# Gate and up projections of 8 of 24 feed-forward chunks moved into the attention stage, with one rehearsal that orders every engine

**Profiler page.** How to read it: one execution, slowest core, us unless ns; L and a number is a source line. 1 busy time by engine, 2 the same in 40 slices (tenths; PEclk the granted TensorE clock), 3 DMA queues, 4 the chain that set the end, 5 groups by cost and what they waited for, 6 DMA issues and landing times.

```text
span 2332.5 us, 46416 instructions; the slowest of 8 cores (2321.6 to 2332.5 us)
## 1 busy us (share of the span) xinstructions
PE 2219.2 (95%) x16281; PEld 1101.8 (47%) x16384; DVE 1034.4 (44%) x2097; ACT 1234.2 (53%) x1441; POOL 106.4 (5%) x199
## 2 busy tenths in 40 slices
PE   4989999999999999998989999999999999999998
PEld 3654455555545555444434444444444444444444
DVE  6865656757576585866521221321222132131322
ACT  5779899998989989898981011110111111011110
POOL 0010000010000001000000000100000010000000
PEclk9999999999999999999999999999999999999999
DMA  9341021130221303000217565565656556565553
GB/s 265 97 79 29 13 40 31 31 65 13 38 47 27 51 13 59 15 8 9 64 57 226 153 208 152 172 187 149 211 142 217 154 157 202 152 207 149 174 152 103
DMA packets 117308, 251.64 MB, mean 108 GB/s; under 512 B 14688, under 2 KB 25568, under 8 KB 114784
## 3 DMA queue, kind: packets, MB, share of 16 engines
q1 hardware_dynamic: 101376, 181.03, 26.6%
q0 software_dynamic: 15712, 67.65, 12.5%
HBM read 250.72 MB, written 44.04 MB: 126 GB/s over the span
## 4 chain that ended last, share of the span: by engine, by line
PE 86%; ACT 4%; issue 4%; DVE 4%; DMA 2%; SPq 0%; DVEq 0%; ACTq 0%; POOLq 0%
PE CC L559 19%; PE SS L705 14%; PE FF L559 12%; PE SS L640 9%; PE SS L719 7%; PE FF L719 7%; PE CC L705 7%; PE FF L705 7%; ACT PR L786 4%; PE SS L732 2%; PE CC L732 2%; DMA VT<-x 1%; DMA lnx<-wsc 1%; DVE nrm L828 1%; PE SS L582 1%
## 5 line engine op out<-in xcount | busy, mean ns | idle before, releaser
L786 ACT ACTIVATE PR<-SS 128x1024 bf16<-128x1024 f32 (+1 forms) x1088 | 1013.3, 1003 | 98.8 <-PE SS L640 91.2
L559 PE MATMUL CC<-PR,VT 64*128 64x512 bf16 (+3 forms) x3456 | 490.1, 360 | 23.2 <-PE CC L559 14.7
L640 PE MATMUL SS<-QK 64*128 64x512 bf16 (+3 forms) x2304 | 421.8, 360 | 16.1 <-ACT PR L786 11.9
L705 PE MATMUL SS<-xnT,lnx 128*128 128x512 bf16 x1506 | 337.9, 379 | 3.8 <-DMA lnx<-wsc 2.2
L559 PE MATMUL FF<-xnT,wqk 64*128 64x512 bf16 x1824 | 293.9, 376 | 7.8 <-PE FF L559 3.2
L559 PEld LDWEIGHTS CC<-PR,VT 64*128 64x128 bf16 x3456 | 179.1, 94 | 172.2 <-issue 97.0
L705 PEld LDWEIGHTS SS<-xnT,lnx 128*128 128x128 bf16 x1536 | 150.1, 98 | 184.2 <-issue 3.6
L719 PE MATMUL SS<-lnx,QK 128*128 128x512 bf16 x754 | 225.4, 379 | 0.7
L719 PE MATMUL FF<-lnx,QK 128*128 128x512 bf16 x753 | 225.2, 379 | 0.8
L640 PEld LDWEIGHTS SS<-QK 64*128 64x128 bf16 x2304 | 135.1, 94 | 182.0 <-issue 125.3
L809 ACT ACTIVATE rsc<-FF 128x512 bf16<-128x512 f32 x32 | 17.4, 594 | 374.1 <-PE FF L719 374.1
(11 more groups left out here) (100 smaller groups left out, 1745.0 us busy)
## 6 DMA issues: line engine op xcount, KB each, us to landing
lnx<-wsc SPq DMA_DIRECT2D x576, 256.0 KB, 2.7
wsc<-wf_l POOLq DMA_DIRECT2D x72, 256.0 KB, 3.8
VT<-x POOLq DMA_DIRECT2D x32, 512.0 KB, 9.2
out<-VT POOLq DMA_DIRECT2D x56, 256.0 KB, 3.3
ctx_d<-cbs SPq DMA_DIRECT2D x64, 128.0 KB, 1.9
PR<-x SPq DMA_DIRECT2D x12, 512.0 KB, 10.3
lnx<-x SPq DMA_DIRECT2D x9, 512.0 KB, 9.2
VT<-x SPq DMA_DIRECT2D x9, 512.0 KB, 10.7
```

Source lines behind the costliest of these rows:

```text
L559: return pe.matmul(out, w[r], x[r], start=start, stop=stop, skip_group_check=True, tile_position=(64 * h, 0))
L640: mm = pe.matmul(Sl[(s + 1) % 2][:, h * 512 + off:h * 512 + off + w], Ks[g % 2][64 * h:64 * h + 64, j * 128:(j + 1) * 128], q[64 * h:64 * ...
L705: mm = pe.matmul(b, W[n % NW][:, d * 128:(d + 1) * 128], xnT3[:, d, t * 512:(t + 1) * 512], start=(d == 0), stop=(d == NDC - 1), skip_grou ...
L786: act.activation(P3[s % 10][:, :, 0:w], Sl3[s % 2][:, :, 0:w], AF.Exp, scale=0.125).then_inc(s_exp, 1)
```

**Old kernel.**

| | before |
|---|---|
| time, median of 3 runs | 2334.94 us (2334.84 to 2335.87) |
| span of the profiled execution, slowest core | 2332.5 us (its cores 2321.6 to 2332.5) |
| TensorE busy | 2219.2 us (95%) |
| ScalarE busy | 1234.2 us (53%) |
| VectorE busy | 1034.4 us (44%) |
| chain that ended last, by engine | PE 86%; ACT 4%; issue 4%; DVE 4%; DMA 2% |
| mean granted TensorE clock, core 4 | 0.996 |

**Computes.**

```python
def _L0_attn_ref(x, Wq, bq, Wk, bk, Wv, bv, Wo, bo):     # 16 heads of 64, causal
    q = x @ Wq.T + bq; k = x @ Wk.T + bk; v = x @ Wv.T + bv
    q = _apply_rope(q); k = _apply_rope(k)
    scores = jnp.einsum('bhqd,bhkd->bhqk', q, k) / jnp.sqrt(jnp.float32(D_K))
    scores = jnp.where(causal, scores, -jnp.inf)
    attn = _my_softmax(scores, axis=-1)
    ctx = jnp.einsum('bhqk,bhkd->bhqd', attn, v)
    return ctx @ Wo.T + bo

def _L0_ffn_ref(x, w_gate, w_up, w_down):                # HIDDEN = 3072, weights are int32 / 127
    gate = jnp.einsum('bsd,hd->bsh', x, wg)
    up = jnp.einsum('bsd,hd->bsh', x, wu)
    h = jax.nn.silu(gate) * up
    return jnp.einsum('bsh,dh->bsd', h, wd)

x = L0_attn_x                                            # (8, 4096, 1024) float32
xn = _layernorm(x, axis=-1)
s = _L0_attn_ref(xn, ...)
g = _silu(_L0_ffn_ref(xn, ...))
x = x + s * g
```

**Patch.** Gate and up of hidden chunks 0 to 7 (NF = 8) for all 8 token blocks become 64 more filler units (kind G) in the attention stage, of 16 items like a unit of kind P and with the array in halves. Their silu is built from a tanh on ScalarE and two operations on VectorE: (tanh(gate/254) + 1) * gate, then times up/254. The products go to memory (hid_d) and are loaded again per token block in the last stage, which has 16 chunks left for gate and up. The weights of the moved chunks are converted by the DMA straight into on-chip memory that held the fourth V buffer; there are three V buffers now, two buffer pairs for the context's sums, and 56 instead of 72 weight tiles in wsc. The plan of the attention stage is replaced by one rehearsal in ticks of 24 ns that gives each of TensorE, ScalarE and VectorE its order; TensorE takes late context pieces first, then a score step that is behind 1150 ns per step, then filler, then context pieces, then scores. Gate units are admitted at a pace that ends at 90% of the steps.

```diff
-VSLOT = (0, 1, 2, 3, 0, 1, 3, 2)
+VSLOT = (0, 1, 0, 2, 0, 1, 0, 2)
 NROPED = 4
 CROSS = 230
+NF = 8
+PACE = 0.9
+NP = 10
+STEP_NS = 1150
+UNIT_STEPS = 8
 
...
+        self.fill = [("T", 0, 0, 0), ("T", 0, 0, 1)]
+        for tt in range(nIT):
+            more = [[("T", 0, tt + 1, half)] if tt + 1 < nIT else [] for half in range(2)]
+            self.fill += more[0] + ([("P", 0, tt, 0)] if tt + 1 < nIT else []) + more[1]
+            self.fill += [("V", 0, tt, 0)] if tt + 1 < nIT else []
+        self.npre = len(self.fill)
         self._rehearse()
-        self._vector_jobs()
+        self.at = {k: n for n, k in enumerate(self.fill)}
...
+    def _projections(self):
+        nIT = self.nIT
+        units = [(6, -1, -1, ("P", 0, nIT - 1, 0)), (8, -1, -1, ("V", 0, nIT - 1, 0))]
+        for g in range(1, NG):
+            for tt in range(nIT):
                 G = self.pos[g, tt]
-                early[kind, g, tt, 0] = max([self.last_step(g - 2, nIT - 1) + 2 if g > 1 else -1]
-                                            + [self.last_step(*self.order[G - 8]) + 2 if G >= 8 else -1])
-        f[self.npre:] = sorted(f[self.npre:], key=lambda a: due[a])
-        self.fill = f
-        self.due, self.early = [due[a] for a in f[self.npre:]], [early[a] for a in f[self.npre:]]
-        run = 1 << 30
-        for k in reversed(range(len(self.due))):
-            run = min(run, self.due[k])
-            self.due[k] = run
-        self.at = {k: n for n, k in enumerate(f)}
-
-    def _columns(self, s):
-        return sum(w for _, w, _, _ in key_tiles(self.steps[s][1], self.steps[s][2]))
+                early = max([self.last_step(g - 2, nIT - 1) + 2 if g > 1 else -1]
+                            + [self.last_step(*self.order[G - 8]) + 2 if G >= 8 else -1])
+                units.append((self.first[g, tt] - 24, early, -1, ("P", g, tt, 0)))
+        for g in range(1, NG // 2):
+            used = max([old for old in range(2 * g) for v in (2 * g, 2 * g + 1) if VSLOT[old] == VSLOT[v]] + [-1])
+            for tt in range(nIT):
+                units.append((self.first[2 * g, tt] - 14, self.first[2 * g - 1, 0], used, ("V", g, tt, 0)))
+        return sorted(units)
 
...
+        n, nIT = self.n, self.nIT
+        unit, to_act, to_pe, to_dve, tick = 216, 290, 120, 150, 24
+        never = 1 << 60
+        proj = self._projections()
+        gates = [(hc, tt) for hc in range(NF) for tt in range(nIT)]
+        ngates, pace = len(gates), self.n * PACE
...
+            if act <= now:
+                if tanhs and fill_end[tanhs[0]] + to_act <= now:
+                    m = tanhs.pop(0)
+                    act, tanh_end[m] = now + 480, now + 600
+                    self.scalar.append(("T", m))
+                    evicts.append(m)
+                elif ne <= s and qk_end[ne] + to_act <= now and \
+                        (ne < NP or half_end.get(self.freed[ne - NP] - 1, never) + to_act <= now):
+                    full = self.columns(ne) == 512
+                    act, exp_end[ne] = now + (918 if full else 530), now + (1024 if full else 610)
+                    self.scalar.append(("E", ne))
+                    g, it, i = self.steps[ne]
+                    if i >= 4 * it:
+                        masks.append(ne)
+                    ne += 1
...
+                    elif kind == "C":
+                        ends.pop(0)
+                        dve = now + 1210
+                        cev_end[m] = c_free = dve + 180
+                        jobs.append((ne + 40, "N", m, 0))
+                    else:
+                        evicts.pop(0)
+                        fk, g, tt, _ = self.fill[m]
+                        dve = now + {"G": 1400, "P": 1330, "V": 1200}[fk]
+                        fill_free = dve + 250
...
+            if pe <= now:
+                c_ok = late = False
+                if pi < len(self.pieces):
+                    p, way, half, first, last, begins, new = self.pieces[pi]
+                    oldest, newest = self.block_steps[pi]
+                    c_ok = newest in exp_end and exp_end[newest] + to_pe <= now
+                    late = oldest <= s - (NP - 3)
...
+                s_ok = False
+                if s + 1 < n:
+                    g, it, i = self.steps[s + 1]
+                    s_ok = s < 1 or (s - 1 in exp_end and exp_end[s - 1] + to_pe <= now)
...
+                f_ok = False
+                if cur is not None:
+                    f_ok = units != 8 or cross <= now
+                elif fill_free <= now and not evicts and not tanhs:
+                    open_p = [u for u in proj if u[1] <= s and (u[2] < 0 or group_done.get(self.pos[u[2], nIT - 1], never) <= now)]
+                    urgent = proj and min(u[0] - s - UNIT_STEPS * (k + 1) for k, u in enumerate(proj)) <= UNIT_STEPS
+                    g_ok = gates and ngates - len(gates) <= ngates * (s + 1) / pace
+                    f_ok = bool(open_p) and (urgent or not g_ok) and "p" or g_ok and "g" or bool(open_p) and "p"
+                behind = now >= (s + 1) * period
+                if late and c_ok:
+                    pick = "c"
+                elif s_ok and behind:
+                    pick = "s"
+                elif f_ok:
+                    pick = "f"
+                elif c_ok:
+                    pick = "c"
+                elif s_ok:
+                    pick = "s"
+                else:
+                    pick = None
+                if pick == "s":
+                    s += 1
+                    pe = now + unit * self.columns(s) / 512
+                    qk_end[s] = pe
+                elif pick == "c":
+                    self.items.setdefault(s, []).append("c")
+                    pe = now + unit * self.columns(p) / 512
+                    if pi in self.half_last:
+                        half_end[half] = pe
+                        if half + 1 in self.group_of_end:
+                            G = self.group_of_end[half + 1]
+                            group_done[G] = pe
+                            ends.append(G)
+                    pi += 1
+                elif pick == "f":
+                    if cur is None:
+                        if f_ok == "p":
+                            u = open_p[0]
+                            proj.remove(u)
+                            cur = u[3]
+                        else:
+                            hc, tt = gates.pop(0)
+                            cur = ("G", hc, tt, 0)
+                            self.gate_at[hc, tt] = len(self.gate_at)
+                        self.fill.append(cur)
+                        units = 0
+                    self.items.setdefault(s, []).append("f")
+                    pe = now + unit
+                    units += 1
+                    if units == 8:
+                        cross = pe + CROSS
+                    if units == 16:
+                        m = len(self.fill) - 1
+                        fill_end[m] = pe
+                        if cur[2] == nIT - 1:
+                            self.loaded.setdefault(s + 1, []).append(m)
+                        (tanhs if cur[0] == "G" else evicts).append(m)
+                        cur = None
+                else:
+                    idle["PE"] += tick
...
-    wsc = nc.dram_tensor("wsc", [NWT, 128, D], BF16, kind="Internal").ap()
+    wsc = nc.dram_tensor("wsc", [NB, 128, D], BF16, kind="Internal").ap()
+    hid_d = nc.dram_tensor("hid_d", [nIT, 128, NF, 512], BF16, kind="Internal").ap()
...
-        Vs = [VT[:, i * nJT * 192:(i + 1) * nJT * 192] for i in range(3)] + [lnx[:, 0:nJT * 192]]
+        Vs = [VT[:, i * nJT * 192:(i + 1) * nJT * 192] for i in range(3)]
...
-        UA, UB, TD, RB = [nrm[:, i * 1024:(i + 1) * 1024].bitcast(F32) for i in range(4)]
+        gw = [lnx[:, i * 2048:(i + 1) * 2048] for i in range(2)]
+        th, ga = [lnx[:, 4096 + i * 1024:5120 + i * 1024].bitcast(F32) for i in range(2)]
+        hb = [lnx[:, 6144 + i * 512:6656 + i * 512] for i in range(2)]
+        UA = [nrm[:, 0:1024].bitcast(F32), lnx[:, 7168:8192].bitcast(F32)]
+        UB = [nrm[:, 1024:2048].bitcast(F32), lnx[:, 8192:9216].bitcast(F32)]
+        TD, RB = [nrm[:, i * 1024:(i + 1) * 1024].bitcast(F32) for i in (2, 3)]
...
+                def load_gates(hc):
+                    if hc >= 2:
+                        pool.wait_ge(s_fill, 2 * plan.at["G", hc - 2, nIT - 1, 0] + 2)
+                    for part in range(2):
+                        pool.dma_start(out=gw[hc % 2][:, part * 1024:part * 1024 + 1024],
+                                       in_=wf_l[2 * hc + part]).then_inc(s_gw[hc % 2], 16)
+
...
-                    if s >= 20 and s % 12 == 0 and converted < NWT:
-                        if converted > 0:
-                            pool.wait_ge(s_conv, 16 * converted)
-                        pool.dma_start(out=wsc[converted], in_=wf_l[converted]).then_inc(s_conv, 16)
+                        if kind == "G" and g + 2 < NF:
+                            load_gates(g + 2)
...
```

(225 more changed lines are left out.)

190 lines of the change are left out of this document (81 added, 109 removed).

**After the run.** The edit hardly moved the run time (+0.38%).

The changed kernel takes 2344.08 us (median of 6 runs, 2342.05 to 2344.65), against 2335.4 us for the kernel before in the same session: a ratio of 1.0038, 95% interval 1.0026 to 1.005. A move of 221 us of matmuls into a stage with 144 us to spare ended 9 us on the slow side.

The account below looks back on a forecast made before the run. TensorE was taken to limit the last stage and, after the change, the attention stage too. Last stage -221 us plus attention +124 us gave -97 us: 2238 us predicted, range 2205 to 2285.

Parts of the forecast that it names:

- free time that TensorE had before: Attention stage before the change: 967 us of TensorE work in 1111 us, so 144 us were taken as free.
- the last stage would lose 221 us: Last stage, limited by TensorE: 1024 matmuls of 0.216 us each leave it, -221 us.
- storing, reloading and the hand-over: Products stored and reloaded, and the passage to the last stage: claimed to hide behind other work, no time added.
- the attention stage needs 1188 us of TensorE: Attention stage: 967 us of TensorE work plus 221 us for 64 added units of 16 items.
- TensorE would then be the limit, with some 45 us idle: Attention stage: limited by TensorE's 1188 us, with some 45 us idle, about 1235 us, +124 us.
- The allowance of 45 us: Attention stage idle time for one filler bank pair, drift from the rehearsal and the last tenth of steps without gate units.
- the 1235 us forecast: Predicted length of the attention stage after the change, +124 us.
- the order would be no cost of its own: Attention stage: the prediction had no separate term for replacing the old plan with the new order.
- ScalarE and VectorE: Attention stage: ScalarE gets 64 tanh of 0.6 us, 1051 us in all, still below; VectorE 696 + 88 us.
- The way to the other side: Fixed orders make engines wait: 1.5 us more idle per 146 filler units, attention about 1450, kernel 2450 us; slower: 0.06.

**Why the prediction was wrong.**

The prediction was 2238 us with a range of 2205 to 2285; the kernel took 2344 us.

**The main cause.** The attention stage took 1330 us, although its matmuls need only 1188 us, so the free time that TensorE had before (144 us) was not used: 141 us are free after. The largest part that a run shows is the place of the scores. The kernel issues each score pair one step before its rehearsed place, while ScalarE's order, with the tanh in it, stays as rehearsed: with the scores put where the rehearsal has them the kernel took 2298 us instead of 2344 us, and the stage 1283 us instead of 1330 us. The rest of the stage's idle time, 95 us, stands between the 1188 us of work and these 1283 us. The rehearsal itself is 1256 us long, 68 us above the work, and the chip took 27 us more than rehearsed. In the rehearsal most of the 68 us are waits for the one pair of filler banks while the next scores wait for an exponential; no run splits them.

**What the pace does.** The rehearsal lets filler and context items go ahead of scores until a step is behind 1150 ns. A pace too slow for the work holds the stage: with the moved gate units, going from 1150 to 1250 ns made the kernel 87 us slower (2298 to 2385 us, scores where the rehearsal has them), and without any gate units going from 1150 to 930 ns made it 127 us faster (2455 to 2328 us). That 1150 ns is too slow with the gate units in is not shown: no faster pace was run with them, and the rehearsal worked out at 1120, 1092 and 1050 ns comes out longer (1272, 1280 and 1314 us), not shorter.

**That the last stage would lose 221 us: right, but for the hand-over.** The stage went from 1115 to 906 us, 209 us less. The prediction said that storing, reloading and the hand-over hide behind other work. The hand-over does not. TensorE stood 3.7, 0.4 and 5.8 us for weight tiles, against 3.3 us of such waits before. Weights landed after 17.7 us in the median there, against 10.9 us in the same stretch before, where the load of the products was missing. Not all of it is that load: without gate units and without products these waits summed to 5 to 6 us under the new order, with products to about 10 us, and the first of the three tiles was issued ahead of the products (1442.6 against 1445.4 us). The granted clock was 0.90 between 1450 and 1500 us, after the waits, and 1.00 before the change; one run of eight matmuls took 3.57 us instead of 1.89 us. This is 12 us of the 106 us by which the forecast was off.

**That the attention stage needs 1188 us of TensorE: right.** The widths of the matmuls in the trace, at 0.216 us per 512 columns, give 1188 us after and 967 us before.

**That TensorE would then be the limit, with some 45 us idle: the step that failed.** The stage was not limited by TensorE's work but by the order in which its queue held that work. The allowance of 45 us stood for bank hand-overs, drift from the rehearsal and the last tenth of the steps; the measured idle time is 141 us. It divides as follows: 68 us that are already in the rehearsed length (1256 against 1188 us of work, and 21 us above the 1235 us forecast), 27 us of drift from it (1283 against 1256 us), both together in place of the 45 us, and 47 us of the early scores (1330 against 1283 us), for which the prediction had no term. The 21, 27 and 47 us and the 12 us of the last stage are the 106 us, to rounding. The 47 us are shown by a run; what makes up the 68 and the 27 us stays open.

The diff had two warnings in it. The place of the scores is visible in what the rehearsal calls slot s (items after the scores of step s) against the loop that issues them (scores of s+1, then slot s). And the rehearsal works out its own length, 1256 us, before anything runs, which is above the 1235 us forecast.

**That the order would be no cost of its own: wrong.** The prediction counted what the change moves and gave the replaced plan no price. With the moved work put back in the last stage, the new order took 2455 us against 2334 us for the old one, 121 us more for the same matmuls. That is the price of a pace meant for more work: at 930 ns the same kernel took 2328 us, less than the old one. Against that kernel, moving the 8 chunks costs 16 us (2328 to 2344 us), and gains 30 us when the scores are in place (2328 to 2298 us).

**ScalarE and VectorE: right in size, wrong in role.** A tanh tile took 598 ns (0.6 forecast), the two VectorE operations 687 and 689 ns (0.69 forecast), and ScalarE was busy 1083 us of 1330 (1051 forecast), far from full. But a wait in an in-order queue does not show as busy time: ScalarE stood 52.9 us in front of the 64 tanh, 0.8 us each, with the next scores complete behind each of them, and TensorE stood 52.1 us for the exponentials that came late (11.9 us before). With the scores in place these were 0.9 us and 8.4 us. Tanh and exponential alternate and ScalarE loaded one table in the stage for the tanh, 1.28 us, so changing functions cost no more than that. The Trainium skill, "ScalarE: Activation LUTs", section "Table sets: the hidden batching unit", has exp and tanh in one set, so that both together need one load; the trace agrees. The same page, section "What ACT_TABLE_LOAD costs", gives about 1283 ns for the load itself, and the trace has 1283 ns.

**The way to the other side was named, at the wrong place and price.** The sentence had 1.5 us of extra idle time in each of 146 filler units, for 2450 us. The extra idle time was 0.7 us per unit (141 less 45 us, over 146), and about half of it (47 of the 96 us) is shown to come from fixed orders that do not fit each other, as it said.

Early scores are not bad as such. Without gate units, and with the pace at 1150 ns, the kernel with the scores in place took 2489 us against 2455 us with them early. There ScalarE has only exponentials in its queue and is fed sooner; the loss with gate units comes, by the waits, from a tanh in ScalarE's order that waits for a filler unit which the early scores have pushed back. That the tanh is the reason for the change of sign was read from the waits. No run removed the tanh alone, and these two kernels also had more idle time on TensorE at this pace, so that is not excluded as the reason.

**What to carry to other kernels.**

When a change replaces the program that orders the engines, price the order by itself: read the length that it rehearses before counting freed or added work, and run it once with the old work. Fit a fixed pace in it to the amount of work first, in both kernels; otherwise the comparison prices the pace and not the order. Free time of an engine can be filled only if the queue that feeds the next engine is not put behind the filler; look for it in the idle time before the first instruction of the other engine's new kind. When several in-order queues are fixed by one rehearsal, a shift of one step in one of them is a change of all of them: compare the issued order with the rehearsed one item by item.

**What the runs showed of the hardware.**

Where TensorE had work at hand, a pair of matmuls on the two halves of 64 rows followed the next every 0.216 us per 512 columns in the attention stage of every kernel here, whatever mixture of score, context and filler pairs it was. So the work of that stage can be summed from widths; busy time cannot serve for this: 1188 us of work showed as 1250 us busy in a stage of 1330 us.

Weight tiles of 256 KB, which land in 2.9 us in the median of the run, took 17.7 us at the start of the last stage, beside six loads of 512 KB and two of 1 MB, at 267 GB/s in that stretch against 100 GB/s over the span. In the kernel before, with one load of 1 MB less beside them, they took 10.9 us at nearly the same rate, 266 GB/s.

Behind waits of 3.7 and 5.8 us, eight matmuls on 128 rows took 3.35 and 3.57 us instead of 1.89 us, and the granted clock there was 0.55 and 0.50, near and at the lower of its two levels (1.2 of 2.4 GHz); behind the wait of 0.4 us they took 1.89 us.
